# Attention kernel: the transpose of a step's reciprocals moves in front of its context products

## The edit

In each pair the call of `turn_reciprocals` stands before the call of `context` and no longer behind it, in the last graph (`LAST_PV_LAG`) as in the others (`PV_LAG`). With it go the wait for the widened reciprocals and the two waits that guard the PSUM bank (`ctx_ready`, `y2_ready`); the signal `pv_made`, which the transpose gave, is now given by the last context product. The mathematics and the number of instructions on the data are the same.

```diff
+            def turn_reciprocals(b, i, lag):
+                if (i - lag) % GROUP:
+                    return
+                graph, k = ago(b, i, lag)
+                if not exists(graph) or lag != pv_lag(graph):
+                    return
+                step = k // GROUP
+                pe.wait_ge(rinv_ready, due(graph, STEPS, step + 1))
+
+                if (n := due(graph, STEPS, step)) is not None:
+                    pe.wait_ge(ctx_ready, n)
+
+                if (n := due(graph, NT, max(step - NT - 1, 0) if step else -1)) is not None:
+                    pe.wait_ge(y2_ready, n)
+                pe.transpose(rinv_ps, rinv_wide[:], ident[:])
+
             def context(b, i, lag):
...
-
-                if (n := due(graph, STEPS, step)) is not None:
-                    pe.wait_ge(ctx_ready, n)
-
-                if (n := due(graph, NT, max(step - NT - 1, 0) if step else -1)) is not None:
-                    pe.wait_ge(y2_ready, n)
                 for c in range(NT):
                     for h in range(GROUP):
                         col = g * P + DH * h
-                        pe.matmul(ctx_acc[DH * h:DH * (h + 1), :], v_use[:, c, col:col + DH],
...
-            def turn_reciprocals(b, i, lag):
...
-                pe.wait_ge(rinv_ready, due(graph, STEPS, k // GROUP + 1))
-                pe.transpose(rinv_ps, rinv_wide[:], ident[:]).then_inc(pv_made, 1)
+                        last = pe.matmul(ctx_acc[DH * h:DH * (h + 1), :], v_use[:, c, col:col + DH],
+                                         probsT[:, step % 2, h, c * P:(c + 1) * P],
+                                         start=(c == 0), stop=(c == NT - 1), tile_position=(0, DH * h))
+                last.then_inc(pv_made, 1)
...
+                    turn_reciprocals(b, second, LAST_PV_LAG)
                     context(b, second, LAST_PV_LAG)
-                    turn_reciprocals(b, second, LAST_PV_LAG)
                     turn(b, first)
                     turn(b, second)
+                    turn_reciprocals(b, second, PV_LAG)
                     context(b, second, PV_LAG)
-                    turn_reciprocals(b, second, PV_LAG)
                     if (b, p) != STACK_LAST_AT:
                         scores(b, first)
                         scores(b, second)
```

More of the change, by code:

```diff
@@ L660, in context @@
                         col = g * P + DH * h
-                        pe.matmul(ctx_acc[DH * h:DH * (h + 1), :], v_use[:, c, col:col + DH],
-                                  probsT[:, step % 2, h, c * P:(c + 1) * P],
-                                  start=(c == 0), stop=(c == NT - 1), tile_position=(0, DH * h))
-            def turn_reciprocals(b, i, lag):
[L666 to L670, removed]
-                pe.wait_ge(rinv_ready, due(graph, STEPS, k // GROUP + 1))
-                pe.transpose(rinv_ps, rinv_wide[:], ident[:]).then_inc(pv_made, 1)
+                        last = pe.matmul(ctx_acc[DH * h:DH * (h + 1), :], v_use[:, c, col:col + DH],
+                                         probsT[:, step % 2, h, c * P:(c + 1) * P],
+                                         start=(c == 0), stop=(c == NT - 1), tile_position=(0, DH * h))
+                last.then_inc(pv_made, 1)
             def out_product(b, i):
```

## The program it belongs to

```python
def _gcn_layer(x, adj, W, b):
    support = jnp.einsum('bnf,fh->bnh', x, W)
    return jnp.einsum('bnm,bmh->bnh', adj, support) + b
...
scores = jnp.einsum('bhqd,bhkd->bhqk', q, k) * SCALE
mask = (adj_matrix + bond_matrix)[:, None, :, :]
scores = scores * mask
attn = jax.nn.softmax(scores, axis=-1)
ctx = jnp.einsum('bhqk,bhkd->bhqd', attn, v)
ctx = ctx.transpose(0, 2, 1, 3).reshape(b, seq_len, EMBED_DIM)
return jnp.einsum('bse,fe->bsf', ctx, Wo) + bo
...
x = _layernorm(x + _L0_gnn_ref(x, adj, ...), axis=-1)
x = _layernorm(x + _L1_gnn_ref(x, adj, adj, ...), axis=-1)
```

## Baseline

| | |
|---|---|
| time, median of 3 runs | 1180.63 us (1180.41 to 1180.83) |
| profiled execution, time / span | 1181.15 us / 1179.0 us |
| granted TensorE clock, mean | 0.997 |
| busy share PE / PEld / DVE / ACT / POOL | 98 / 85 / 78 / 66 / 38% |
| chain that ended last | PE 93%, DVE 2%, ACT 2%, issue 1% |
| TensorE on the transpose of reciprocals (L672) | 128 times |

### One profiled run, no edit

One profiled execution on the slowest core, in us unless ns is written; L12 is line 12 of the kernel. 1 busy time (PEld: TensorE's weight loads), 2 busy tenths in 40 slices (PEclk: granted clock), 3 DMA queues, 4 the chain that ended last, 5 costly groups with the idle time before them and its releaser, 6 DMA issues.

```text
span 1179.0 us, 30989 instructions
## 1 busy us (share of the span) xinstructions
PE 1154.8 (98%) x10881; PEld 1005.6 (85%) x10881; DVE 923.6 (78%) x2608; ACT 774.7 (66%) x1764; POOL 444.7 (38%) x1162
## 2 busy tenths in 40 slices
PE   8999999999999999999999999999999999999986
PEld 6778888888988888888888889889898888889765
DVE  4668787887878788787887878879787887877786
ACT  4266666676666676666766666667666766666775
POOL 4223252433425344252533425334252533524253
PEclk9999999999999999999999999999999999999998
DMA  7283838657395764838647396664948648376670
GB/s 218 35 182 48 177 49 166 103 70 155 63 171 82 108 140 64 170 60 161 109 67 159 55 174 87 98 145 64 171 65 156 110 64 167 55 112 96 83 134 20
DMA packets 93368, 130.07 MB, mean 110 GB/s; under 512 B 7576, under 2 KB 44576, under 8 KB 93216
## 3 DMA queue, kind: packets, MB, share of 16 engines
q1 hardware_dynamic: 93216, 128.09, 60.8%
HBM read 44.18 MB, written 8.39 MB: 45 GB/s over the span
## 4 chain that ended last, share of the span: by engine, by line
PE 93%; DVE 2%; ACT 2%; issue 1%; POOL 1%; DMA 0%; SPq 0%; POOLq 0%; DVEq 0%; ACTq 0%
PE job L492 37%; PE turn L635 18%; PE ctx_ps L661 11%; PE score L617 10%; PE job L568 8%; PE ctx_ps L492 4%; PE ctx_ps L672 3%; PE job L547 2%; PE job L584 1%; ACT probs L743 1%; ACT probsT L731 1%; DMA adj_in<-in_adj 0%; DVE hids_l L975 0%; DVE hids_h L973 0%; DVE probs L848 0%
## 5 line engine op out<-in xcount | busy, mean ns | idle before, releaser
L743 ACT ACTIVATE probs<-probs,shift 128x512 f32<-128x512 f32 x512 | 366.6, 720 | 66.8 <-POOL shift L1090 66.4
L848 DVE CUSTOM_DVE_ANT_0 probs<-score,mask 128x512 f32<-128x512 f32 x512 | 331.8, 685 | 54.2 <-PE score L617 53.9
L635 PE MATMUL turn<-ident,probs 128*128 128x128 f32 x2048 | 270.3, 273 | 8.0 <-ACT probsT L731 7.7
L635 PEld LDWEIGHTS turn<-ident,probs 128*128 128x128 f32 x2048 | 233.7, 140 | 32.2 <-ACT probs L743 11.1
L1090 POOL TENSOR_SCALAR shift<-rowmax 128x1 f32<-128x1 f32 x512 | 109.5, 216 | 392.7 <-DVE rowmax L848 390.0
L731 ACT ACTIVATE probsT<-turn 128x512 f32<-128x512 f32 x384 | 226.2, 589 | 38.6 <-PE turn L635 38.4
L617 PE MATMUL score<-k_stack,q_stack 128*128 128x512 f32 x496 | 176.3, 436 | 0.2
L661 PE MATMUL ctx_ps<-probsT,v_use 128*32 128x128 f32 x4096 | 138.4, 276 | 0.0
L661 PEld LDWEIGHTS ctx_ps<-probsT,v_use 128*32 128x32 f32 x4096 | 104.0, 109 | 22.2 <-issue 21.6
L1137 POOL CAST ctxT_h<-ctx_full 128x128 fp32r<-128x128 f32 x128 | 37.2, 291 | 182.8 <-DVE ctx_full L916 182.8
L743 ACT ACTIVATION_READ_ACCUMULATOR probs<-probs,shift 128x1 f32 x512 | 99.6, 194 | 0.0
(11 more groups left out here) (125 smaller groups left out, 2661.1 us busy)
## 6 DMA issues: line engine op xcount, KB each, us to landing
mask<-in_adj SPq DMA_DIRECT2D x64, 256.0 KB, 6.2
k_stack<-k_h SPq DMA_DIRECT2D x62, 256.0 KB, 5.6
k_stack<-k_l SPq DMA_DIRECT2D x62, 256.0 KB, 7.6
adj_in<-in_adj SPq DMA_DIRECT2D x15, 1024.0 KB, 15.5
q_stack<-q_h SPq DMA_DIRECT2D x60, 256.0 KB, 9.4
q_stack<-q_l SPq DMA_DIRECT2D x60, 256.0 KB, 10.8
x_in<-in_x SPq DMA_DIRECT2D x16, 512.0 KB, 14.5
v_use<-v_new SPq DMA_DIRECT2D x32, 256.0 KB, 11.8
```

The source lines that it names most:

```text
L635: last = pe.transpose(turn_ps[k % 2][:, c * P:(c + 1) * P], probs[:, ring, c * P:(c + 1) * P], ident[:])
L743: act.activation(ring, ring, ACT.Exp, bias=shift[:, k % 8:k % 8 + 1], scale=SCORE_SCALE, accum_out=rowsum[:, step % 2, h:h + 1]).then_inc( ...
L848: dve.tensor_tensor_reduce(probs[:, soft(b, i), :], score_ps[i % 2][:], mask[:, t, :], 1.0, float(np.finfo(np.float32).min), ALU.mult, ALU ...
```

## Measured

New time over old: 1.013, so slower.

The kernel after takes 1195.77 us (median of 4 runs, 1195.57 to 1197.18), the kernel before 1180.62 us on the same chip: 1.013 times as long, 95% interval 1.0118 to 1.0142, or 15.15 us more. It is slower.

What follows compares the result with a forecast made beforehand. TensorE, busy 98% of the span, was taken to bound the kernel. 1180.6 + 6 for the exchange + 10 for the stalls = 1196.6 us without the small stalls, some perhaps recovered: predicted 1196 us, range 1187 to 1203.

Steps and rivals of the forecast that it cites:

- Where the kernel is bound: TensorE, busy 98% of the span with 93% of the chain of waits: lengthening its own sequence comes straight out as time.
- The stalls: Before the context, TensorE waits for VectorE's widened reciprocals in one step per graph: 0.65 us, 15 times, about 10 us.
- a second step of each graph: Another step where VectorE's copy ends at 585.57, against 585.69 - 0.17 = 585.52: worth 0.1 us, 1 to 2 us in all.
- The cost of the place: Transpose costs 0.11 us in front of the context against 0.08 behind, 128 times: 4 us, taken as 6 with exposed load.
- allowance: Up to 0.05 us more per step if the scores' first weight load, behind the context, is now exposed.
- The idle stretches around the context: 0.17 us ahead of context loads and 0.20 us behind come from changing between 128-wide and 32-wide tiles; both changes remain.
- the strongest way to a faster kernel: Idle behind the context belongs to the transpose and its wait and vanishes: 26 us less 16, about 1171 us; faster 0.10.

Runs made afterwards that it cites:

- run 449: Not a label of a run: a count of 449 instructions TensorE had run, in the kernel after with step 3 behind the context in every graph, 1190.34 us.

## Review

### Why the prediction was right

**The cause.** The kernel is 15.15 us slower (1195.77 against 1180.62 us) chiefly because TensorE, which works in order, now stands before the context for reciprocals that VectorE has not widened yet, and before the change it ran the context in that time. Putting back the 14 transposes that wait longest, those of step 3 of graphs 0 to 13, takes 8.3 us off (1187.51 us); leaving TensorE's order alone and making those reciprocals one mask operation earlier on VectorE takes 7.6 us off (1188.14 us); moving this step alone in the kernel before adds 9.3 us (1189.93 us).

**Where the kernel is bound: held.** The prediction said that what lengthens TensorE's own sequence comes straight out as time. TensorE was busy 98% of the span and had next to no waits. The lag behind the kernel before, once built up in a step, is carried through all later graphs, to 15.3 us at the end of graph 14; only in the last graph and behind it 0.75 us comes back.

**The stalls: held, a little off in their parts.** The prediction had 15 waits of 0.65 us, about 10 us, of which 0.09 us each was a guess for the signal's way from VectorE to TensorE, and 0.1 us in a second step of each graph. Measured, the load follows the copy's end by 0.05 us, and the context comes 0.60 us later in step 3 of 14 graphs. The measured parts are 14 x 0.60 = 8.4 us; one of 0.81 us and one of 0.19 us near the end, where little other work lies between a mask operation and the next context; one of 0.33 us in step 1 of graph 3, where the copy already ended 0.25 us later in the kernel before than in the other graphs; and 13 x 0.09 = 1.2 us in step 1. Together they are 10.9 us, 10.2 us without the 0.04 to 0.05 us that step 3 loses among the eight transposes ahead of the wait. The prediction's own sum left the small ones out and said so.

**The cost of the place: right in sign, its allowance too big.** The difference per transpose was put at 0.03 us plus up to 0.05 us for a weight load of the scores that might now be exposed, 6 us in all. With the transpose in front in 64 steps that have no stall the kernel took 1182.96 against 1180.73 us, 0.035 us each, or 4.5 us for 128. Without any transpose but the first it took 1171.55 us, so behind the context one cost 0.071 us and in front it costs 0.071 + 0.035 = 0.106 us, about what one of the eight there takes (0.90 / 8 = 0.11 us). The exposed load costs almost nothing: the allowance beyond the 0.03 us was the term that was mis-sized. Then 4.5 us and the 10.2 to 10.9 us make 14.7 to 15.4 us, where 15.15 us were measured. That the forecast of 1196 us came within 0.3 us of the measured time is in part luck: the place was put 1.5 us too high and the stalls 0.2 to 0.9 us too low.

**The idle stretches around the context: held.** The prediction took the 0.17 us ahead of the context's loads and the 0.20 us behind them for the change between 128-wide and 32-wide tiles, and named as the strongest way to a faster kernel that the 0.20 us belong to the transpose behind it (about 1171 us). They stay at 0.17 us (0.12 us where the transpose in front has waited) and 0.20 us in the kernel after, and at 0.17 and 0.20 us in the one without the transposes. So they follow the borders of the context's 32-wide loads and not the transpose of reciprocals. The Trainium skill, TensorEngine Tiling (Array Packing), section Key Properties, says that changing the tiling mode drains TensorE; by that rule neither order saves a stretch, and the traces agree with their two stretches per step. That it is the drain and not another effect of the border no run here isolates.

**What was not foreseen.** A program with step 3 put back in every graph took 1190.34 us, not the 1187.5 us of its near twin that puts it back in graphs 0 to 13. In its trace TensorE is idle for 2.05 us in the middle of a context, between two loads that wait for no other engine, and then its granted clock is 0.50 for 3.4 us, where the twin's stays at 1.00. What stops it is left open. A candidate, which no run tests, is that TensorE ran out of code. The trace has 89 packets of 16 KB on the instruction queue 8, and 1.46 MB over TensorE's 22813 records is 64 bytes each, so they may be TensorE's instructions. When the packet under way from 1140.4 to 1141.9 us had landed, TensorE had run 449 instructions beyond what the packets before it held, and 421 is the most in any of the other seven traces.

### What to carry to other kernels

On an engine that is the bottleneck and works in order, a small instruction placed behind a long block hides the lateness of its input; placed in front of the block it makes the whole block wait. Before such a move, take from the trace, for every repetition and not the typical one, the end of the last producer against the start of the instruction's new place: here 96 of 128 steps had room, and of the other 32 two lost at most 0.05 us and 30 carried 10.9 of the 15.15 us. If the move is wanted for other reasons, it is the producer in those few steps that has to come first.

### What the runs showed of the hardware

- What an instruction costs TensorE depends on its place: the same 128x128 transpose costs 0.071 us behind the context, where the first weight loads of the scores come with it, and 0.106 us in the stream of other transposes.
- From the end of VectorE's copy to the start of the weight load that waited for it: 0.05 us (31 times in the kernel after).
- TensorE can lose 2.05 us between two loads of one unbroken block with no wait on another engine (one of eight programs here, at 1141 us of its span); neither the kernel before nor its near twin shows that stretch. After this stop its granted clock was 0.50 for 3.4 us, and the program lost 2.9 us in all.
